# One GpSimd subtract cut into three, and an 8-element copy moved from VectorE to ScalarE

## What was changed

The subtract of `chunk_lo`, 1560 elements per partition in one GpSimd instruction, becomes three of 520 elements, two rows each; the last of them signals. The copy of columns 0 and 128 in `fold_pair`, 8 elements per partition for a pair of channels, leaves VectorE; ScalarE makes it in a new function `fold_first`, called ahead of the first `channel_hi` of a pair, with a semaphore of its own. `channel_hi` and the load into the buffer of the raw input wait for both semaphores.

```diff
@@ load_raw (SyncE)
                     wait(sp, "fold_done", p - RAWS + 1 - WIDE // 2)
+                    wait(sp, "fold_first", p - RAWS + 1 - WIDE // 2)
@@ chunk_lo (GpSimd)
                 pool.wait_ge(S["xc_hi"], k + 1)
-                G.tensor_tensor(conv_in[:, k % 2, 1], x1t[:, k % 2], conv_in[:, k % 2, 0], ALU.subtract).then_inc(S["xc_lo"], 1)
+                for i in range(3):
+                    rows = slice(2 * i, 2 * i + 2)
+                    ins = G.tensor_tensor(conv_in[:, k % 2, 1, rows], x1t[:, k % 2, rows], conv_in[:, k % 2, 0, rows], ALU.subtract)
+                ins.then_inc(S["xc_lo"], 1)
@@ ScalarE
+            def fold_first(p):
+                if not wide(2 * (p - 2)):
+                    wait(act, "raw_lo", 2 * (p - 2) + 2)
+                act.wait_ge(S["norm_done"], p + 1)
+                A.copy(fold[:, p % 2, :, :, :, 0].rearrange("p f c k -> p (c k) f"),
+                       raw[:, p % RAWS].rearrange("p c k w -> p (c k) w")[:, :, 0:P + 1:P]).then_inc(S["fold_first"], 1)
+
@@ channel_hi (ScalarE)
+                if c == 0:
+                    fold_first(p)
+                act.wait_ge(S["fold_first"], p + 1 - WIDE // 2)
                 act.wait_ge(S["fold_done"], p + 1 - WIDE // 2)
@@ fold_pair (VectorE)
                 e = fold[:, k].rearrange("p f c k w -> p f (c k) w")
-                V.tensor_copy(e[:, :, :, 0].rearrange("p f n -> p n f"), a[:, :, 0:P + 1:P])
                 V.tensor_tensor(e[:, 0, :, 1:P], a[:, :, 1:P], a[:, :, W - 1:P:-1], ALU.add)
                 V.tensor_tensor(e[:, 1, :, 1:P], a[:, :, 1:P], a[:, :, W - 1:P:-1], ALU.subtract).then_inc(S["fold_done"], 1)
```

More of the change, by code:

```diff
@@ L118, in frft_conv_kernel @@
         names = """consts_in dft_in mats_in w_in setup_p setup_v setup_a setup_mm g_ready parts_done gcol_hi gcol_lo gcol_ready gfull_hi gfull_lo gfull_ready sum_ready mid_ready mid_in link
-            st1_bn st1_v st1_p st1_read st1_a link1 norm_done fold_done raw_hi raw_lo
+            st1_bn st1_v st1_p st1_read st1_a link1 norm_done fold_first fold_done raw_hi raw_lo
             s1_mm z_hi z_lo zmid_in0 zmid_in1 s2_mm odd_done y_free sq_done sum_done r_done d_done p_done rec_done q_done u_done sgn_done ang_done
```

## The computation

```python
def _frft2d(x, ax, ay):
    y = _frft_1d(x, ay)                       # chirp, fft, chirp, ifft, chirp
    y = jnp.swapaxes(_frft_1d(jnp.swapaxes(y, -1, -2), ax), -1, -2)
    return y

def _L0_conv_ref(x, alpha, w):
    Y = _frft2d(x.astype(jnp.complex64), alpha, alpha)
    out = jnp.concatenate([jnp.abs(Y), jnp.angle(Y) / PI], axis=1)
    return jnp.einsum('oc,bchw->bohw', w, out).astype(x.dtype)
...
x = x + _L0_conv_ref(_gn(x), L0_conv_alpha, L0_conv_w)
x = x + _L1_conv_ref(_gn(x), L1_conv_weight)
```

## Where the time went without the edit

| | us |
|---|---|
| median of 3 runs | 1881.48 (1880.57 to 1881.95) |
| the profiled execution | 1880.94 |
| its span in the trace | 1879.0 |
| TensorE busy (matmul) | 1700.5 (90%) |
| VectorE busy | 1395.2 (74%) |
| ScalarE busy | 1297.7 (69%) |
| GpSimd busy | 1278.0 (68%) |

### Profiler output for the unedited kernel

One profiled execution on the slowest core, in us unless ns is written; L12 is line 12 of the kernel. 1 busy time (PEld: TensorE's weight loads), 2 busy tenths in 40 slices (PEclk: granted clock), 3 DMA queues, 4 the chain that ended last, 5 costly groups with the idle time before them and its releaser, 6 DMA issues.

```text
span 1879.0 us, 25075 instructions
## 1 busy us (share of the span) xinstructions
PE 1700.5 (90%) x8352; PEld 865.6 (46%) x8352; DVE 1395.2 (74%) x2025; ACT 1297.7 (69%) x1768; POOL 1278.0 (68%) x992
## 2 busy tenths in 40 slices
PE   2989989888886699899999898999999999999998
PEld 1434434344443355455555455455555544444443
DVE  7677777888988999788789999687889854443111
ACT  1588888877766888777678888677778872224442
POOL 1477777776776777877777777777777784336653
PEclk8899999999998899999999999999999999999999
DMA  3122222377752235767753335667732349964332
GB/s 113 34 90 79 101 90 82 121 259 259 271 185 94 92 108 191 248 244 255 240 166 119 119 118 205 235 244 250 262 115 89 120 162 363 337 231 132 119 114 84
DMA packets 225488, 316.57 MB, mean 168 GB/s; under 512 B 17776, under 2 KB 159312, under 8 KB 225360
## 3 DMA queue, kind: packets, MB, share of 16 engines
q1 hardware_dynamic: 225360, 314.96, 49.1%
HBM read 179.77 MB, written 134.74 MB: 167 GB/s over the span
## 4 chain that ended last, share of the span: by engine, by line
PE 59%; DVE 21%; ACT 9%; issue 8%; POOL 2%; DMA 0%; ACTq 0%; SPq 0%; DVEq 0%
PE psum L977 27%; PE psum L922 12%; PE psum L933 10%; PE psum L956 8%; ACT L480 3%; DVE Z L708 2%; DVE pol L737 2%; DVE trf L714 2%; ACT Z L455 2%; DVE sq L726 2%; DVE fold L702 2%; DVE bst L552 2%; DVE fold L704 1%; ACT sq L469 1%; ACT trf L481 1%
## 5 line engine op out<-in xcount | busy, mean ns | idle before, releaser
L977 PE MATMUL psum<-conv_in,convw 128*128 128x512 f16 x2880 | 643.0, 380 | 7.9 <-DVE outs L760 5.5
L977 PEld LDWEIGHTS psum<-conv_in,convw 128*128 128x128 f16 x2880 | 277.9, 97 | 367.4 <-issue 35.9
L933 PE MATMUL psum<-Grow,split 128*128 128x512 f16 x1536 | 374.3, 396 | 47.6 <-DVE Z L708 40.0
L956 PE MATMUL psum<-Gcol,Z 128*128 128x254 f16 (+1 forms) x2208 | 277.5, 273 | 4.9 <-issue 4.9
L499 ACT ACTIVATE outs<-psum,gn 128x512 f32<-128x512 f32 x128 | 99.5, 777 | 257.7 <-PE psum L977 190.3
L922 PE MATMUL psum<-arena,mixw 128*128 128x512 f32 x512 | 246.6, 610 | 33.9 <-issue 33.8
L369 POOL TENSOR_TENSOR sq<-sq,pol 128x512 f32<-128x512 f32 x128 | 171.7, 1342 | 154.1 <-ACT sq L476 153.8
L933 PEld LDWEIGHTS psum<-Grow,split 128*128 128x128 f16 x1536 | 152.5, 103 | 239.4 <-issue 84.5
L350 POOL TENSOR_TENSOR conv_in<-x1t,conv_in 128x1560 f16<-128x1560 f32 x64 | 202.5, 3164 | 84.2 <-ACT conv_in L493 84.2
L469 ACT ACTIVATE sq<-trf 128x512 f32<-128x512 f32 x256 | 147.2, 623 | 152.6 <-DVE trf L721 99.7
L956 PEld LDWEIGHTS psum<-Gcol,Z 128*128 128x128 f16 x2208 | 214.8, 98 | 70.7 <-issue 38.7
(11 more groups left out here) (160 smaller groups left out, 2563.2 us busy)
## 6 DMA issues: line engine op xcount, KB each, us to landing
pol_dram<-pol SPq DMA_DIRECT2D x128, 512.0 KB, 2.9
arena<-pol_dram SPq DMA_DIRECT2D x128, 512.0 KB, 5.8
x1t<-x_dram SPq DMA_DIRECT2D x64, 640.0 KB, 4.8
raw<-x SPq DMA_DIRECT2D x64, 512.0 KB, 4.4
arena<-x SPq DMA_DIRECT2D x128, 256.0 KB, 5.5
x_dram<-arena SPq DMA_DIRECT2D x256, 128.0 KB, 2.8
out<-outs SPq DMA_DIRECT2D x256, 128.0 KB, 2.2
Zmid<-Z SPq DMA_DIRECT2D x184, 2.0 KB
```

The source lines that it names most:

```text
L933: ins = T.matmul(psum[:, f, :], split[:, k, xt, f, c, kb, :], Grow[:, gt, kb].rearrange("p i r -> p (i r)"), start=(kb, xt, gt) == terms[0 ...
L956: ins = T.matmul(dst, Z[:, m % 2, f, zt, ri, P * j:P * j + P], Gcol[:, gt, c0:c0 + 2 * w], start=(ri, zt, gt) == terms[0], stop=f == 1 and ...
L977: ins = T.matmul(psum[:, 5 + n, :], convw[:, b % 2, wt, (0, 2, 1)[n], kx, :], conv_in[:, k % 2, xt, blocks, 4 - kx:4 - kx + W], start=(kx, ...
```

## Forecast, written ahead of the run

VectorE was taken to bound the stretches without mixing, TensorE those with mixing. Gains of 10, 7 and 2 us, less 1 us for GpSimd, summed to 18 us, so 1863.5 us; the 8-in-10 range was 1853 to 1876 us.

## On the chip

Faster: a run takes 1.6% less time than it did.

The changed kernel took 1849.62 us (median of 4 runs, 1849.41 to 1852.13) against 1881.16 us before (4 runs, 1880.57 to 1881.95): a ratio of 0.9835, 95% interval 0.9818 to 0.9852, or 31.5 us less. The forecast was faster, but with 1863.5 us, and its range ended at 1853.

The account below looks back on a forecast made before the run.

Parts of the forecast that it names:

- The copy sits out GpSimd's long subtract: In the fold, VectorE's 8-element copy took 2.34 us because it waited out GpSimd's 3.14 us subtract.
- The move takes the wait away: Copy moved from VectorE to ScalarE: its waits go, out of about 38 us the copy holds in the chain.
- the wait passes to the fold's adds: Strongest way to slower: fold's adds and subtracts inherit the wait, nothing saved, about 1888 us; slower by over 0.2%: 0.06.
- The split is a cost: GpSimd's subtract in three pieces adds 0.7 us per chunk; GpSimd's longer chunk gives back 1 us of the gain.
- Nothing to be had while mixing runs: Mixing stretches: TensorE bounds the kernel, idling only 5 us of 240 from 760 to 1000 us; no gain counted.
- Without mixing, TensorE caps the gain: Stretches bound by VectorE: 10 us of 12 from 600 to 760 us, 7 of 16 from 1000 to 1150 us.
- Everything else: After 1400 us and before 600 us: another 2 us gained; GpSimd's longer chunk gives back 1 us.

## Review

### Why the prediction was right in its direction and wrong in its size

The change is 31.5 us faster (1849.62 us, ratio 0.9835). The forecast was 18 us, and its range ended at 1853 us. The main cause of the gain is that GpSimd's instruction got shorter. VectorE's fold (the copy, the add and the subtract of `fold_pair`, for each pair of channels) could not do its work while GpSimd's 3.15 us subtract of `chunk_lo` was under way; cut into three, the subtract lets VectorE in after a piece of 1.2 us. Alone, the split made the kernel 28.3 us faster (ratio 0.9850, 0.9836 to 0.9865), and the move of the copy alone 13.6 us (0.9931, 0.9915 to 0.9948); the two overlap, because they take away parts of the same waits.

Point by point:

- *The copy sits out GpSimd's long subtract.* Right, and the row before showed it: the copy ran from 1080.02 to 1082.36 us, and the subtract ended at 1082.32. The Trainium skill says of these two engines (SBUF — State Buffer, section "SBUF: two separate sides") that a pair of SBUF ports which they share is held exclusively: whoever starts first has it for the whole instruction and the other is blocked, and on VectorE's side this goes for instructions with two inputs in SBUF, against a GpSimd instruction that reads SBUF. The trace agrees: with the move alone the fold's add, otherwise 0.62 us, took 3.14 us beside the subtract and ended 0.55 us after it. The traces show the wait and its length, not the ports.
- *The move takes the wait away.* This step failed. The forecast credited the gain to taking the copy off VectorE and had "the wait passes to the fold's adds" only as the way to a slower kernel. With the move alone just that happened, and the add lasted up to 3.44 us. The kernel still became 13.6 us faster: 1.2 us in each of six pairs of channels in which copy and add had waited in turn (7.4 us), 0.75 us in four cases of the signed angle, the next instruction with two inputs in SBUF on VectorE behind the fold (3.0 us), and 0.07 us in each of the other 40 folds (3.0 us).
- *The split is a cost.* This step failed too, by its sign. Its price was sized well: GpSimd's subtract rose from 3.16 us a chunk to 3 x 1.278 = 3.83 us, 0.7 as forecast. But the forecast booked that as 1 us lost and saw no gain in it, and it is the part that brings 28.3 us alone: the three lines of the fold fell from 181.4 to 137.1 us with it.
- *Nothing to be had while mixing runs.* This step failed too. The forecast put the term at zero, because TensorE idled only 5 us of 240 there. It gave 4.2 and 4.8 us in two stretches with mixing (786 to 1010 and 1153 to 1376 us of the trace before), the largest part of the 13.5 us by which the sum was short. TensorE was 98% busy in the first of them, but 4.1 of its 5.3 us of idle time were caused by the fold. The timeline before, in one such step, and below it the same step after:

```profile
867.88 2.63 DVE L702 COPY fold<-raw 128x8 f32<-128x8 f32 x1
...
874.43 0.68 DVE L744 TENSOR_TENSOR arena<-psum,arena 128x512 f32<-128x512 f32 x1
...
875.21 1.96 PE L922 MATMUL psum<-arena,mixw 128*128 128x512 f32 x4 [1.35 <-issue]
```
```profile
855.67 1.18 DVE L716 TENSOR_TENSOR fold<-raw 128x508 f32<-128x508 f32 x1
...
861.15 0.68 DVE L757 TENSOR_TENSOR arena<-psum,arena 128x512 f32<-128x512 f32 x1
...
861.93 1.95 PE L935 MATMUL psum<-arena,mixw 128*128 128x512 f32 x4 [0.30 <-issue]
```

  A step of mixing makes two products (L922, L935 after). The second writes the bank that VectorE's sum of the first (L744, L757 after) reads, and TensorE's program waits for that sum. VectorE's queue runs in order, so a fold held for 2.5 us ahead of that sum holds TensorE for 1.35 us, once in four channels. The profile calls it "issue"; the releaser is seen only in the program and in the timeline of VectorE. After the change the wait is 0.30 us. There are three such waits in the first of the two stretches, 3.2 of its 4.2 us. The runs agree: with the split alone, which brings the fold in such a step from 4.9 to 2.8 us, the two stretches got 4.0 and 5.7 us shorter; with the move alone, which leaves it at 4.8, 0.2 and 2.0.
- *Without mixing, TensorE caps the gain.* The forecast counted 10 us in the first such stretch, and 7 in the second, where it let TensorE's 11 us of idle time set the limit. Cut from the start of the last product of one mixing to that of the first of the next, the two stretches got 10.0 us shorter (560.7 to 750.3 us before, 559.7 to 739.3 after) and 10.5 us (975.1 to 1167.8, then 960.8 to 1143.0). So the first size was right and the second 3.5 us too small: the idle time was a limit, but more of it came back than was counted. From channel 88 to 100 (1010 to 1153 us before) TensorE's idle time fell by 7.5 us, from 11.2 to 3.7, while the stretch got 10.1 us shorter; the rest is 2.6 us less of busy time (131.87 to 129.28), with seven matmuls that lie in other stretches after the change (both traces have 8352 in all).
- *Everything else.* Counted as 2 us less 1 for GpSimd; the stretches up to channel 56 and from channel 116 gave 3.2 and 0.9. The kernel with the split alone is 1.7 us ahead at channel 56 too, before any chunk is split, so about that much of the first is the scatter of one execution.

Shorter waits in one place are not the whole account. With three pieces the signed angle took 121.8 us in all instead of 104.8: part of the wait had passed on to it. With the move and two pieces of 780 elements it took 101.8, and that kernel, though its fold waits longer (the fold's subtract up to 2.15 us instead of 1.75, add and subtract 18.3 us more in all), took 1847.09 us (ratio 0.9815, 0.9800 to 0.9830). Whether two pieces are better than three is not settled; the intervals overlap.

### What to carry to other kernels

Where an instruction of a few elements takes microseconds on VectorE, look for the GpSimd instruction that ends with it, and ask what comes next in VectorE's queue: the next instruction with two inputs in SBUF takes over the wait, so moving the first one away is worth less (13.6 us here) than shortening GpSimd's (28.3 us). Judge such a change by VectorE's whole busy time, not by the group of rows that shrinks: here its change followed that of the kernel's time within 3.1 us in each of four kernels. That the two are so close is an observation on these kernels, not a rule. A stretch in which TensorE is 98% busy can still give time back if its short idle gaps end at a product that waits for the engine that gets faster.

### What the runs showed of the hardware

- VectorE and GpSimd alternate by whole instructions. The fold's subtract, which follows the add at once, shows the length of the GpSimd instruction that comes between them: its longest case is 1.75 us beside pieces and other instructions of 512 and 520 elements, 2.15 us where GpSimd's subtract comes in two pieces of 780, and 3.62 us with one of 1560.
- It holds the other way too: with the move alone the GpSimd product of 512 elements that came behind GpSimd's subtract took 1.72 us while the fold's add was finishing, and 1.26 us in its shortest case. Its record begins while it is still held.
- Only some of VectorE's instructions wait. Before the change those with two inputs in SBUF (the signed angle 0.67 to 2.50 us) and small copies (8 elements 0.10 to 2.94, 10 elements 0.16 to 1.25) did. The low part of Z, with one input in PSUM, took 1.15 to 1.23 us in all 128 cases, and the long reciprocal, with one input, 3.29 to 3.35 in all 35, also where GpSimd's subtract ran beside it.
- Cutting a GpSimd subtract costs little by itself: the shortest pieces took 3.14 us for 1560 elements, 1.66 for 780 and 1.17 for 520, so three pieces come to 3.5 us. The mean in the changed kernel is higher, 1.278 us a piece, as pieces are held by VectorE in their turn (up to 1.63 us).
